# Four blocks' table sums moved from VectorE to accumulating transfers, in the first dense-expert stage

## What was changed

Blocks 4 to 7 of ffn1a are no longer summed by VectorE. SyncE loads their first table straight into x (512 KB for a block), behind the ordinary loads of blocks 2 and 3, blocks 6 and 7 once two further tables of blocks 4 and 5 are in; GpSimd then issues three transfers for each block that add the other tables to x in SBUF, each after the one before has landed, and between them its part of the normalizations. VectorE waits for the third addition before it takes the block's moments. The weights of the mixing stage are loaded after these base loads and not between the loads of block 3 and block 4. The loops of VectorE's and GpSimd's rounds in this stage are written out.

```diff
--- before.py
+++ after.py
@@ -115,13 +115,16 @@
         body(*(number(c) if c < n else None for c in range(b, b + 3)))
 
 
-def staged(eng, body, n, start=0):
+def staged(eng, body, n, start=0, written_out=False):
 
 
     def peeled(rounds):
         for w in rounds:
             body(*(number(b) if 0 <= b < n else None for b in range(w + 2, w - 3, -1)))
 
+    if written_out:
+        peeled(range(start, n + 2))
+        return
     peeled(range(start, 2))
     with eng.Fori(0, (n - 4) // 2) as i:
         body((2 * i + 4, 0, i + 2), (2 * i + 3, 1, i + 1), (2 * i + 2, 0, i + 1), (2 * i + 1, 1, i), (2 * i, 0, i))
@@ -1303,7 +1306,10 @@
 class Combine:
 
 
-    def __init__(self, nc, sc, name, x, sums, spare):
+    def __init__(self, nc, sc, name, x, sums, spare, summed=()):
+        self.summed = summed
+        self.base_landed = {b: sc.sem(f"{name}_base_landed{b}") for b in summed}
+        self.sum_step = {b: sc.sem(f"{name}_sum_step{b}") for b in summed}
         self.nc, self.x, self.sums = nc, x, sums
         self.parts = spare[:, 0:2 * 2 * NTAB * (BT // 2) * D].bitcast(F32)\
             .rearrange("p (h n t d) -> p h n t d", h=2, n=NTAB, d=D)
@@ -1319,6 +1325,21 @@
 
         rows = tables(self.sums)[n][:, 0:BT].rearrange("q (h t) d -> q h t d", h=2)
         self.nc.sync.dma_start(self.parts[:, :, n], rows).then_inc(self.first_landed[n], 16)
+
+    def sp_base(self, b):
+
+        tiles = slice(b * BT, (b + 1) * BT)
+        self.nc.sync.dma_start(self.x[:, tiles, :], tables(self.sums)[0][:, tiles]).then_inc(self.base_landed[b], 16)
+
+    def pool_add(self, b, n):
+
+        g, tiles = self.nc.gpsimd, slice(b * BT, (b + 1) * BT)
+        if n == 1:
+            g.wait_ge(self.base_landed[b], 16)
+        else:
+            g.wait_ge(self.sum_step[b], 16 * (n - 1))
+        g.dma_start(self.x[:, tiles, :], tables(self.sums)[n][:, tiles], accum_op=ALU.add)\
+            .then_inc(self.sum_step[b], 16)
 
     def sp(self, b):
         for half in range(2):
@@ -2103,10 +2124,16 @@
             def _(sp):
                 opened.wait(sp)
                 if combine:
-                    for b in range(2, NB):
-                        combine.sp(b)
-                        if b == 3 and load_next:
-                            load_next()
+                    combine.sp(2)
+                    combine.sp(3)
+                    sp.wait_ge(ln.transposed, 1)
+                    combine.sp_base(4)
+                    combine.sp_base(5)
+                    for b in (6, 7):
+                        sp.wait_ge(combine.sum_step[b - 2], 32)
+                        combine.sp_base(b)
+                    if load_next:
+                        load_next()
                 if x_out is not None:
                     with sp.Fori(0, NB) as b:
                         sp.wait_ge(y_added, 2 * b + 2)
@@ -2116,7 +2143,28 @@
             @block.gpsimd
             def _(pool):
                 opened.pool()
-                each(pool, ln.pool, NB, 1 if combine else 2)
+                if combine:
+                    ln.pool(number(1))
+                    ln.pool(number(2))
+                    combine.pool_add(4, 1)
+                    combine.pool_add(5, 1)
+                    combine.pool_add(4, 2)
+                    combine.pool_add(5, 2)
+                    combine.pool_add(4, 3)
+                    ln.pool(number(3))
+                    combine.pool_add(5, 3)
+                    combine.pool_add(6, 1)
+                    combine.pool_add(7, 1)
+                    ln.pool(number(4))
+                    combine.pool_add(6, 2)
+                    combine.pool_add(7, 2)
+                    ln.pool(number(5))
+                    combine.pool_add(6, 3)
+                    combine.pool_add(7, 3)
+                    ln.pool(number(6))
+                    ln.pool(number(7))
+                else:
+                    each(pool, ln.pool, NB, 2)
                 if following:
                     following.pool_first()
 
@@ -2198,6 +2246,8 @@
                     v.tensor_tensor(rows, ps_y[:], rows, ALU.add).then_inc(y_added, 1)
 
                 def moments(j):
+                    if combine and j[0] in combine.summed:
+                        dve.wait_ge(combine.sum_step[j[0]], 16 * (NTAB - 1))
                     ln.dve_moments(j, tile_of(j))
 
                 def work(j2, j1, j0, je, jy):
@@ -2216,10 +2266,10 @@
                             hidden(je, m, 1)
                         if m == 1 and jy:
                             add(jy, 0)
-                        if m == 0 and j2 and combine:
+                        if m == 0 and j2 and combine and j2[0] not in combine.summed:
                             combine.dve(j2, 0)
                         if m == 2 and j2:
-                            if combine:
+                            if combine and j2[0] not in combine.summed:
                                 combine.dve(j2, 1)
                             moments(j2)
                         if m == 2 and following and jy and not je:
@@ -2231,7 +2281,7 @@
                     combine.dve(number(1), 0)
                     combine.dve(number(1), 1)
                     moments(number(1))
-                staged(dve, work, NB)
+                staged(dve, work, NB, written_out=combine is not None)
 
             @block.scalar
             def _(act):
@@ -2793,7 +2843,7 @@
         x_landed = {b: sc.sem(f"x_landed{b}") for b in bounds[:-1]}
         gathered = [sc.sem(f"gathered{g}") for g in range(NM)]
         spare = sc.sb("spare", [P, 2 * NT * SB * ME], BF16)
-        combine = [Combine(nc, sc, f"combine{n}", x, sums, spare) for n in range(2)]
+        combine = [Combine(nc, sc, f"combine{n}", x, sums, spare, (4, 5, 6, 7) if n else ()) for n in range(2)]
         added = [sc.sem(f"added{p}") for p in range(NADD)]
         lent = sc.sb("lent", [P, LENT])
         gw = GateWeights(nc, sc, w, lent)
```

## The computation

```python
x = x + 0.5 * L0_ffn(layernorm(x))    # routed experts, 32, top 4, capacity 160
x = x + L0_attn(layernorm(x))
x = x + 0.5 * L0_ffn(layernorm(x))    # its rows are summed in four tables
x = x + 0.5 * L1_ffn(layernorm(x))    # 8 experts, top 2, computed densely: "ffn1a"
x = x + L1_attn(layernorm(x))
x = x + 0.5 * L1_ffn(layernorm(x))    # "ffn1b"

def L1_ffn(x):                        # x: 4096 rows of 256
    top_scores, selected = top_k(x @ router_w.T, 2)
    gate = softmax(top_scores)
    return sum over the two selected e of gate_e * ((silu(x @ w1[e]) * (x @ w3[e])) @ w2[e])
```

## Baseline

| | |
|---|---|
| median of 3 runs | 1071.22 us (1066.29 to 1071.61) |
| profiled execution, its time | 1067.35 us |
| profiled execution, its span | 1065.2 us |
| TensorE busy, share of the span | 944.8 us, 89% |
| VectorE busy, share of the span | 713.2 us, 67% |
| ScalarE busy, share of the span | 550.9 us, 52% |
| GpSimd busy, share of the span | 371.9 us, 35% |
| additions of pairs of tables (L1351), both layers that are summed so | 28 of 1.22 us |

### Its profile

One profiled execution on the slowest core, in us unless ns is written; L12 is line 12 of the kernel. 1 busy time (PEld: TensorE's weight loads), 2 busy tenths in 40 slices (PEclk: granted clock), 3 DMA queues, 4 the chain that ended last, 5 costly groups with the idle time before them and its releaser, 6 DMA issues. The chain is left out here.

```text
span 1065.2 us, 17766 instructions
## 1 busy us (share of the span) xinstructions
PE 944.8 (89%) x5432; PEld 583.8 (55%) x5432; DVE 713.2 (67%) x2534; ACT 550.9 (52%) x1066; POOL 371.9 (35%) x452
## 2 busy tenths in 40 slices
PE   6999699999999799989998999957786999994896
PEld 4756566655566367757666656523343555652442
DVE  4678433237886588865796323279986899964885
ACT  6722134334666867668312333256666455544993
POOL 3104778740000133331027887511101456431110
PEclk9999899998999999999899999958888999996998
DMA  9868988965451552122539888685500000000112
GB/s 320 320 219 284 186 206 200 217 151 170 154 158 39 202 199 104 40 91 99 197 80 150 210 207 182 127 270 177 158 1 1 1 1 0 0 1 0 37 44 79
DMA packets 79656, 140.73 MB, mean 132 GB/s; under 512 B 16304, under 2 KB 47392, under 8 KB 77472
## 3 DMA queue, kind: packets, MB, share of 16 engines
q1 hardware_dynamic: 64224, 117.57, 32.1%
q0 software_dynamic: 15360, 22.29, 14.2%
HBM read 82.17 MB, written 58.72 MB: 132 GB/s over the span
## 5 line engine op out<-in xcount | busy, mean ns | idle before, releaser
L737 POOL DMA_INDIRECT ffn_sums<-ffn0a_xT,ffn0a_into x40 | 62.7, 1566 | 16.6 <-issue 9.2
L737 POOL DMA_INDIRECT ffn_sums<-ffn0b_xT,ffn0b_into x40 | 62.5, 1563 | 13.6 <-issue 10.1
L2316 PE MATMUL main_ps_k<-dense_first_xb,main_w 128*128 128x512 bf16 x128 | 43.1, 422 | 14.1 <-ACT ffn1b_silu L2251 7.4
L2741 PE MATMUL main_ps_k<-mixing_first_xk,mixing_wk 128*128 128x512 f32 (+1 forms) x96 | 47.0, 613 | 4.2 <-POOL main_opened_mark L1987 4.2
L1193 DVE TENSOR_TENSOR ffn0a_h<-ffn0a_sg,ffn0a_ps_b 128x160 f32<-128x160 f32 x32 | 10.3, 321 | 53.1 <-ACT ffn0a_sg L1028 53.0
L1193 DVE TENSOR_TENSOR ffn0b_h<-ffn0b_sg,ffn0b_ps_b 128x160 f32<-128x160 f32 x32 | 10.3, 321 | 52.9 <-ACT ffn0b_sg L1028 52.8
L2746 PE MATMUL attn_ps_r<-mixing_first_xr,mixing_wr 128*128 128x512 f32 (+1 forms) x96 | 45.2, 593 | 0.0
L2756 PE MATMUL attn_ps_y<-mixing_wv,attn_out 128*128 128x256 f32 (+1 forms) x192 | 43.0, 380 | 1.2 <-ACT attn_yn L2698 1.2
L1801 DVE COPY_PREDICATED main_spare<-attn_attend_causal,attn_attend_ps_a 128x1024 f32<-128x1024 int32 x32 | 39.8, 1297 | 5.9 <-issue 5.9
L888 PE MATMUL ffn0b_ps_b<-main_x,ffn0b_h 128*32 128x256 f32 (+2 forms) x144 | 43.5, 403 | 0.0
L888 PE MATMUL ffn0a_ps_b<-main_x,ffn0a_h 128*32 128x256 f32 (+2 forms) x144 | 43.5, 403 | 0.0
(11 more groups left out here) (499 smaller groups left out, 2620.1 us busy)
## 6 DMA issues: line engine op xcount, KB each, us to landing
main_spare<-ffn_sums SPq DMA_DIRECT2D x28, 1024.0 KB, 5.4
main_x<-w_experts SPq DMA_DIRECT2D x16, 1536.0 KB, 7.0
ffn_sums<-main_lent SPq DMA_DIRECT2D x36, 512.0 KB, 6.0
ffn_sums<-main_x SPq DMA_DIRECT2D x28, 512.0 KB, 3.7
ffn_rows<-ffn0a_early SPq DMA_DIRECT2D x8, 512.0 KB, 9.3
main_spare<-ffn_sums SPq DMA_DIRECT2D x8, 512.0 KB, 4.6
ffn_rows<-ffn0b_early SPq DMA_DIRECT2D x8, 512.0 KB, 3.1
x_out<-main_x SPq DMA_DIRECT2D x8, 512.0 KB, 2.9
```

What stands on the lines that cost most here:

```text
L737: g.indirect_dma_start(out=sums[:, :], out_offset=IndirectOffsetOnAxis(ap=into[:, at, j:j + 1], axis=0), in_=ys[:, n % NY, :], in_offset=N ...
L2316: ins = mm(ps[:], wt[:, k, m * P:(m + 1) * P], xb[:, p, k, :], start=k == 0, stop=k == KD - 1)
L2741: ins = mm(ps_k[0:rows, m % 2], wk[:, k, at:at + rows], xk[:, p, k, :], start=k == 0, stop=k == KD - 1)
```

## Measured

The change made the kernel faster: 1057.46 us (median of 6 runs, 1054.99 to 1060.76) against 1069.12 us for the kernel before (6 runs, 1066.29 to 1071.61).

The account below looks back on a forecast made before the run. VectorE was taken to bound the four summing rounds of blocks 4 to 7, TensorE close behind. Gain 6.1 us, less 1 for the chain, plus 1 for TensorE idling less: about 6 off 1071.2, so 1065 us, range 1058 to 1075.

Parts of the forecast that it names:

- VectorE bounds the summing rounds: First dense stage, blocks 4 to 7: VectorE hardly waits in rounds of 13.44 us, and TensorE stands close behind it.
- GpSimd's order: GpSimd issues in order, so block 3's normalization may stand a microsecond or two behind a wait for a transfer.
- the length of a round without a sum: Blocks 4 to 7: all four rounds fall from 13.44 to 11.92 us, making the stage 4 x 1.52 = 6.1 us shorter.
- TensorE being idle less: Rounds of the first dense stage: a somewhat shorter round because TensorE idles less, 1 us added to the gain.
- the new chain: Base load, then three additions of 5 to 6 us each; block 4 whole at about 735 us; 1 us taken off.
- The strongest way to the other side: 512 KB accumulations take 10 us or more, block 4 comes 12 us late, kernel about 1078 us; slower by over 0.5%: 0.16.

## Looking back

### Why the time fell twice as far as predicted

**The main cause.** The stage works in rounds; one is measured here from VectorE's first product of the hidden layer to that of the next round, and named by the block whose four tables are summed in it. The additions of blocks 4 to 7 on VectorE set the length of four rounds, and with them gone three of the four take 10.02 to 10.19 us instead of 13.45, 10.0 us less together. That VectorE was the bound is shown from both sides: with the additions left out and everything else as in the kernel before, these three rounds took 9.99 to 10.19 us; with TensorE kept at full clock by added matmuls and the additions kept, they took 13.44 to 13.46 us.

**What was right.** The prediction said that VectorE bounds the summing rounds and that their shortening reaches the end of the kernel. Both hold: the five rounds from block 4's on are 10.6 us shorter in the trace, and the medians differ by 11.7 us. It also said that GpSimd's order might hold block 3's normalization a microsecond or two behind a wait for a transfer; it was 3.2 us.

**The step that failed: the length of a round without a sum.** I read it from the one round of the kernel before without a sum that I had, the one behind block 7's, 11.92 us, and took 4 x 1.52 = 6.1 us as the gain; for TensorE being idle less I added 1 us. That round was not representative, because TensorE ran more than half of it at its lower level, 1.2 GHz: its granted clock over the round is 0.71. TensorE's stretches in the kernel before (length, busy us, granted clock, DMA share, GB/s):

```profile
780.00:784.00 4.00, 1.49 (x7) 1.00 0.00 0
784.00:786.00 2.00, 1.63 (x9) 0.80 0.01 4
786.00:792.00 6.00, 5.89 (x17) 0.50 0.01 3
```

TensorE was busy 1.49 of 4.00 us from 780 to 784 us, waited 1.90 us for VectorE until 784.25, and from 786 to 792 us its granted clock was 0.50. The Trainium skill, "TensorE: Matmul & The Clock Gate", section "What's actually happening", says that the clock has only the two levels, 1.2 and 2.4 GHz, and that a gate chooses by how busy the engine has lately been; the trace agrees, with 0.50 behind the idle stretch and 1.00 in every one of these rounds from block 5's on after the change. What the clock cost is measured: with eight added matmuls in TensorE's wait, the clock stayed at 1.00 and the same round took 9.45 us, 2.47 less. Between the two lie a second trace of the kernel before, 11.40 us at 0.76, and the kernel before with its loops written out, 10.70 us at 0.84.

So the low clock entered my sum twice. It hid about 1.8 us in each of three relieved rounds (10.1 instead of 11.92), and it hid that the round behind them, in which the change removes nothing, would fall as well: 11.92 to 9.45 us after the change. Together that is 7.9 us, where my term for it was 1. Nor was that round complete but for the sum, as I had called it: VectorE takes no moments in it, and at the full clock it is 0.6 to 0.7 us shorter than the relieved rounds. Stretches of the kernel after, for the rounds of blocks 4 and 5 and the round behind block 7 (length, busy us of TensorE, weight loads, VectorE, ScalarE, GpSimd, then clock, DMA share, GB/s):

```profile
732.90:748.22 15.32, 11.05 (x63) 5.58 (x62) 9.12 (x44) 9.54 (x20) 6.67 (x12) 0.70 1.04 258
748.22:758.41 10.19, 9.10 (x67) 4.78 (x66) 9.12 (x44) 9.11 (x20) 3.96 (x7) 1.00 1.05 202
778.53:787.98 9.45, 8.20 (x64) 4.58 (x65) 7.63 (x36) 8.42 (x18) 0.00 (x0) 1.00 0.00 0
```

The sum by rounds is now: 6.10 us as predicted, 5.45 more in three rounds, 2.47 in the round behind, less 3.40 in the round of block 4, told below: 10.62 us.

In the second row TensorE, VectorE and ScalarE are busy 9.10 to 9.12 us each of 10.19, so the busy times do not show TensorE as the next bound, as I had assumed.

**The second mis-sized term: the new chain.** I charged it 1 us. The round of block 4 took 15.32 us, 1.88 more than before and 5.2 more than the three behind it. Block 3's normalization stood on GpSimd behind the third addition of block 4, which waited for the second; ScalarE waited 6.84 us for it, against 3.46 before. With VectorE's additions left out and no accumulating transfer at all, ScalarE's wait was again 3.46 us and that round took 11.91 us, so by these two traces the transfers and GpSimd's order cost 3.4 us in it. TensorE's low clock in this round, 0.70, is not their doing alone: without transfers it was 0.76. The three additions of block 4 took 6.0, 5.5 and 7.8 us to land, and the block was whole at about 741.4 us (the last was issued at 733.55), where I had 735. But VectorE took its moments at 744.01 without a wait for a transfer, so what cost was GpSimd's order behind a wait, and not a late block. With GpSimd doing block 3's normalization ahead of the third addition, the round took 13.56 and 12.38 us in two traces, but in the second of them the next round took 15.05 us, as the following normalization stood behind another wait. Whether the 3.4 us can be had back reliably stays open.

That the time came within 0.5 us of the range that I gave is partly luck: I added 1 us where 7.9 came, and took off 1 us where 3.4 came, and these two errors have opposite signs.

**The strongest way to the other side** that I had named, additions of 10 us or more, did not come: the twelve took 5.3 to 9.3 us.

**Written-out loops.** The change also writes out the loops of VectorE's and GpSimd's rounds. That alone made the kernel before 4.9 us faster (ratio 0.9954, 0.9926 to 0.9982, that is 1.9 to 7.9 us); 0.3 us of it lies in each of the four summing rounds. I had not counted it at all. In the rounds it is no second source beside the additions: once these are gone, rounds in loops and written out are the same within 0.1 us.

### What to carry to other kernels

When a round without the removed work is taken from the same trace as the forecast for the others, its granted clock must be read with its length: here 11.92 us at 0.71 was 9.45 us at 1.00. Relieving the bounding engine can also take away the waits behind which TensorE's clock fell, so the gain can reach rounds in which nothing was removed. Work that is moved into another engine's program puts its waits ahead of that engine's small tasks; look at what stands behind each wait, in every round.

### What I had not expected of the hardware

- The accumulating transfers occupied the DMA engines longer per byte than the plain ones. In the 130 us from 690 to 820 after the change, the table of queues has these rows (packets and bytes, and the share of 16 engines' time):

```profile
q0 software_dynamic: 1728, 6.29, 27.1%
q1 hardware_dynamic: 6177, 10.23, 23.7%
```

  That is 6.29 MB in 35.2 us of all engines' time, 179 GB/s, for the twelve accumulations, and 10.23 MB in 30.8 us, 332 GB/s, for the loads, a ratio of 1.9; in the same window of the kernel before, plain loads alone moved 316 GB/s by the same reckoning. The first mixing weights, issued beside the accumulations, landed in 11.7 us instead of 6.1; TensorE first uses them at 816.8 us, and no wait for them shows. The Trainium skill, "DMA: Bandwidth & Descriptors", section "Issuing engines are not separate DMA queues", says that transfers started by ScalarE, SyncE or GpSimd run interleaved on the same 16 DMA engines; the 11.7 us in place of 6.1 agree.
- In the loop, where block numbers and so addresses and wait counts come from registers, the second addition of a pair starts 0.11 us later than in the written-out rounds (1.36 against 1.25 us behind its predecessor), and a round that VectorE bounds is 0.3 us longer. Which of the registers' uses costs this is not shown.
